# Local attention: two groups of heads issue their logits together, from different 32-partition rows

**Profiler page.** One profiled execution on the slowest core, in us unless ns is written; L12 is line 12 of the kernel. 1 busy time (PEld: TensorE's weight loads), 2 busy tenths in 40 slices (PEclk: granted clock), 3 DMA queues, 4 the chain that ended last, 5 costly groups with the idle time before them and its releaser, 6 DMA issues. The chain is left out here.

```text
span 2004.5 us, 47147 instructions
## 1 busy us (share of the span) xinstructions
PE 1800.8 (90%) x15172; PEld 1371.9 (68%) x15173; DVE 1654.3 (83%) x3678; ACT 1312.8 (65%) x3629; POOL 500.0 (25%) x669
## 2 busy tenths in 40 slices
PE   5878888888868999999999999999999999979997
PEld 2436666666656777777777777777777777767776
DVE  6887888888878999999999999999999999944445
ACT  1116667666736878778788787887878878743442
POOL 2133334333232121211211212112121121100552
PEclk9988999999968999999999999999999999989998
DMA  2015000000022211212112111121121211130224
GB/s 59 0 33 69 1 0 0 0 0 0 0 85 56 51 30 27 50 29 46 33 26 50 29 37 42 26 50 29 31 46 28 50 29 26 45 90 22 75 69 142
DMA packets 74742, 75.76 MB, mean 38 GB/s; under 512 B 15289, under 2 KB 67138, under 8 KB 70466
## 3 DMA queue, kind: packets, MB, share of 16 engines
q1 hardware_dynamic: 70338, 66.07, 14.5%
q0 software_dynamic: 4352, 9.05, 1.3%
HBM read 22.25 MB, written 18.25 MB: 20 GB/s over the span
## 5 line engine op out<-in xcount | busy, mean ns | idle before, releaser
L1284 DVE TENSOR_REDUCE smin<-psum 128x1 f32<-128x1024 f32 (+7 forms) x512 | 384.2, 750 | 27.2 <-PE psum L1153 23.0
L1366 ACT ACTIVATE prob_long<-psum,smin 128x1024 f32<-128x1024 f32 (+3 forms) x256 | 244.3, 954 | 177.5 <-DVE smin L1284 174.4
L1151 PE MATMUL psum<-ks,qs 128*128 128x512 f32 (+3 forms) x768 | 296.0, 385 | 14.3 <-ACT prob_long L1366 11.9
L655 ACT ACTIVATE prob<-psum,smin 128x128 f32<-128x128 f32 x512 | 183.2, 386 | 144.0 <-DVE smin L604 143.8
L1152 PE MATMUL psum<-ksw,qs 128*128 128x512 f32 (+3 forms) x768 | 257.0, 347 | 0.0
L1162 PE MATMUL psum<-ident,prob_long 128*128 128x128 f32 x1664 | 228.4, 275 | 1.2 <-ACT probT_long L1375 1.2
L802 POOL CAST ws<-wkh 128x128 fp32r<-128x128 f32 x33 | 9.9, 300 | 870.1 <-PE psum L1101 870.0
L1176 PE MATMUL psum<-probT_long,v 128*64 128x256 f32 (+1 forms) x1792 | 193.9, 367 | 0.4 <-ACT probT_long L1375 0.3
L1162 PEld LDWEIGHTS psum<-ident,prob_long 128*128 128x128 f32 x1664 | 177.8, 141 | 12.2 <-issue 10.8
L1292 DVE TENSOR_SCALAR prob_long<-prob_long,recip 128x1024 f32<-128x1024 f32 (+3 forms) x256 | 175.8, 687 | 9.0
L1151 PEld LDWEIGHTS psum<-ks,qs 128*128 128x128 f32 x768 | 145.1, 189 | 54.6 <-ACT prob_long L1366 34.3
(11 more groups left out here) (251 smaller groups left out, 4187.4 us busy)
## 6 DMA issues: line engine op xcount, KB each, us to landing
ksw<-ks SPq DMA_DIRECT2D x66, 512.0 KB, 5.4
rows_of_slots<-zero SPq DMA_DIRECT2D x9, 528.0 KB, 8.1
xg<-rows_of_slots SPq DMA_DIRECT2D x18, 264.0 KB, 2.8
rows<-rows_of_tokens SPq DMA_DIRECT2D x64, 64.0 KB, 5.1
yg<-results_of_tokens SPq DMA_DIRECT2D x16, 256.0 KB, 4.1
rows_of_tokens<-xn SPq DMA_DIRECT2D x8, 256.0 KB, 2.3
out_x<-x SPq DMA_DIRECT2D x8, 256.0 KB, 2.7
results_of_tokens<-ys,dest POOLq DMA_INDIRECT x72, 2.2
```

The lines of the kernel that those rows point to most:

```text
L655: last = nc.scalar.activation(prob[:, h, :], bS[g % 2][:, (h % Q4) * P:(h % Q4 + 1) * P], ACT.Exp, bias=smin[:, h:h + 1], scale=-1.0, accu ...
L1151: nc.tensor.matmul(bS[j % 2][:, o:e], qs[:, u, h, q], ks[:, u, h, o:e], start=True, stop=False, skip_group_check=True)
L1284: nc.vector.tensor_reduce(smin[:, j:j + 1], bS[j % 2][:, 0:(qt + 1) * P], AX.X, ALU.min).then_inc(smin_ready, 1)
L1366: nc.scalar.activation(prob[j % 2][:, j % NP // 2, 0:n], bS[j % 2][:, 0:n], ACT.Exp, bias=smin[:, j:j + 1], scale=-1.0, accum_out=sums[:, ...
```

**Starting point.**

- time, median of 3 runs (lowest to highest): 2003.02 us (2001.16 to 2005.84)
- time of the profiled execution: 2006.26 us
- its span: 2004.5 us
- PE busy: 1800.8 us (90%)
- DVE busy: 1654.3 us (83%)
- ACT busy: 1312.8 us (65%)
- POOL busy: 500.0 us (25%)
- logits matmuls of local attention (L743), first and last start: 151.1 and 548.7 us
- qe (L584), busy over the 32 tiles: 128.6 us

**Reference program.**

```python
B, N, C = x.shape
Dh = C // H                      # H = 16, Dh = 8
scale = Dh ** (-0.5)
pad = W // 2                     # W = 64
...
logits = jnp.einsum('bnqhd,bnkhd->bhnqk', qb, kn) * scale
...
win = (rel >= -pad) & (rel <= pad - 1)
...
logits = jnp.where(valid[None, None], logits, NEG)
attn_local = jax.nn.softmax(logits, axis=-1)
out_local = jnp.einsum('bhnqk,bnkhd->bnqhd', attn_local, vn).reshape(B, N, H, Dh)
...
xn = _layernorm(x, axis=-1)
x = x + _L0_attn_ref(xn, ...) + _L0_ffn_ref(xn, ...)
xn = _layernorm(x, axis=-1)
x = x + _L1_attn_ref(xn, ...) + _L1_ffn_ref(xn, ...)
```

**Change tried.** The queries are spread over four heads instead of sixteen: qe holds, for each h of a group, the head h of all four groups at once, each group's on its own 32 partitions (the mask qmask4 is the sum of the four groups' masks). The logits of a head are a matmul over 32 partitions, 32g to 32g+31. Two groups are issued together, in the slots 0 and 2, with their matmuls alternating between the two groups' rows and between two banks. There are four banks for logits; the output of the attention and the projection share a bank, and so do the values, the transposed global probabilities and the global logits. The global steps move: the logits from slot 1 to 2, the shift on VectorE from 1 to 2, the exponential from 2 to 3, the normalisation from slot 3 to slot 0 of the next tile, the transposes from 0 to 1, and the values' matmul from 2 to 3.

```diff
--- before.py
+++ after.py
@@ -234,11 +234,15 @@
     nc.gpsimd.tensor_copy(m.mask[W:P], bc(maskB[W:P], 1, 5)).then_inc(done, 1)
     pool.wait_ge(done, 14)
 
+    nc.gpsimd.tensor_tensor(m.qmask2[:], m.qmask[:, 0:2 * Q0], m.qmask[:, 2 * Q0:4 * Q0], ALU.add).then_inc(done, 1)
+    pool.wait_ge(done, 15)
+    nc.gpsimd.tensor_tensor(m.qmask4[:], m.qmask2[:, 0:Q0], m.qmask2[:, Q0:2 * Q0], ALU.add).then_inc(done, 1)
+    pool.wait_ge(done, 16)
     nc.gpsimd.memset(m.mask[0:W, 0, 0:W // 2], -MASKED).then_inc(done, 1)
     nc.gpsimd.memset(m.mask[W:P, 4, P - W // 2:P], -MASKED).then_inc(done, 1)
-    pool.wait_ge(done, 16)
+    pool.wait_ge(done, 18)
     nc.gpsimd.memset(m.vp[:], 0.0).then_inc(done, 1)
-    pool.wait_ge(done, 17)
+    pool.wait_ge(done, 19)
 
 
 def norm0_experts(core, io, m):
@@ -518,7 +522,7 @@
         vgT = sb("vgT", [P, B, H0, G0])
         vgw = sb("vgw", [P, B, 2, C])
         qt = sb("qt", [P, 2, P])
-        qe = sb("qe", [P, 2, H0, P])
+        qe = sb("qe", [P, 2, Q0, P])
         kw = sb("kw", [P, 2, KW])
         xw = sb("xw", [P, 2, KW])
         gmin = sb("gmin", [P, H0]); gsum = sb("gsum", [P, H0]); grec = sb("grec", [P, H0])
@@ -531,11 +535,12 @@
 
         (own, vg_done, vg_spread, vgw_done, vgw_out, front, v_done, vp_ready, sg_done, gs_ready,
          gexp_done, gpn_ready, gpT_done, gpT_ready, s_done, smin_ready, exp_done, recip_ready, p_ready, pT_done, pT_out, o_done,
-         oT_ready, y_done, x_done) = sems(
+         oT_ready, y_done, x_done, gsum_ready, grec_ready) = sems(
             nc, ctx, "own vg_done vg_spread vgw_done vgw_out front v_done vp_ready sg_done gs_ready "
             "gexp_done gpn_ready gpT_done gpT_ready s_done smin_ready exp_done recip_ready p_ready pT_done pT_out o_done "
-            "oT_ready y_done x_done")
-        bS, bP, bO, bV, bG, bY = core.bank[0:2], core.bank[2:4], core.bank[4], core.bank[5], core.bank[6], core.bank[7]
+            "oT_ready y_done x_done gsum_ready grec_ready")
+        bS, bP, bO, bV = core.bank[0:4], core.bank[4:6], core.bank[6], core.bank[7]
+        bY, bG = bO, bV
         FRONT = 4
         zero = sb("zero", [P, 8, ROW]); spare = sb("spare", [P, BLOCKS, ROW - C], I32)
         (zero_made, slots_zero, slots_spare) = sems(nc, ctx, "zero_made slots_zero slots_spare")
@@ -581,7 +586,7 @@
                 nc.gpsimd.tensor_copy(xw[:, u, :], m.xnT[:, wcols]).then_inc(front, 1)
                 nc.gpsimd.tensor_copy(qt[:, u, :], m.qT[:, cols]).then_inc(front, 1)
                 nc.gpsimd.tensor_copy(kw[:, u, :], m.kT[:, wcols]).then_inc(front, 1)
-                nc.gpsimd.tensor_tensor(qe[:, u, :, :], bc(m.qT[:, cols], 1, H0), bc(m.qmask[:], 2, P), ALU.mult).then_inc(front, 1)
+                nc.gpsimd.tensor_tensor(qe[:, u, :, :], bc(m.qT[:, cols], 1, Q0), bc(m.qmask4[:], 2, P), ALU.mult).then_inc(front, 1)
             nc.gpsimd.memset(zero[:], 0.0).then_inc(zero_made, 1)
             nc.gpsimd.iota(spare[:], [[P, BLOCKS], [0, ROW - C]], base=2 * T, channel_multiplier=1).then_inc(zero_made, 1)
             steps(pool, NT, step)
@@ -601,7 +606,7 @@
 
             def smallest(it, u, g):
                 dve.wait_ge(s_done, NG * it + g + 1)
-                nc.vector.tensor_reduce(smin[:, Q4 * g:Q4 * g + Q4], bS[g % 2][:].rearrange("p (h k) -> p h k", h=Q4), AX.X, ALU.min).then_inc(smin_ready, 1)
+                nc.vector.tensor_reduce(smin[:, Q4 * g:Q4 * g + Q4], bS[g][:].rearrange("p (h k) -> p h k", h=Q4), AX.X, ALU.min).then_inc(smin_ready, 1)
 
             def normalise(it, u, g):
                 hs = slice(Q4 * g, Q4 * g + Q4)
@@ -618,8 +623,10 @@
 
             def global_normalise(it):
                 dve.wait_ge(gexp_done, it + 1)
-                chain.link(nc.vector.tensor_reduce(gsum[:], gp[:], AX.X, ALU.add))
-                chain.link(nc.vector.reciprocal(grec[:], gsum[:]))
+                nc.vector.tensor_reduce(gsum[:], gp[:], AX.X, ALU.add).then_inc(gsum_ready, 1)
+                dve.wait_ge(gsum_ready, it + 1)
+                nc.vector.reciprocal(grec[:], gsum[:]).then_inc(grec_ready, 1)
+                dve.wait_ge(grec_ready, it + 1)
                 after(dve, gpT_done, it)
                 nc.vector.tensor_tensor(gpn[:].rearrange("p (h g) -> p h g", h=H0), gp[:], bc(grec[:], 2, G0), ALU.mult).then_inc(gpn_ready, 1)
 
@@ -636,14 +643,14 @@
                 old = entered(it, u, g, 1)
                 if live(old[0]):
                     normalise(*old)
-                if g == 1 and live(it):
+                if g == 2 and live(it):
                     global_shift(it)
                 if g == 2 and live(it - 2):
                     add(it - 2)
                 if g == 3 and live(it - 2):
                     emit_tile_stats(nc, core.x, m.st, it - 2)
-                if g == 3 and live(it):
-                    global_normalise(it)
+                if g == 0 and live(it - 1):
+                    global_normalise(it - 1)
             run(dve, slot, chain.start)
 
         @block.scalar
@@ -652,7 +659,7 @@
                 act.wait_ge(smin_ready, NG * it + g + 1)
                 after(act, pT_done, NG * (it - 1) + g + 1)
                 for h in range(Q4 * g, Q4 * g + Q4):
-                    last = nc.scalar.activation(prob[:, h, :], bS[g % 2][:, (h % Q4) * P:(h % Q4 + 1) * P], ACT.Exp,
+                    last = nc.scalar.activation(prob[:, h, :], bS[g][:, (h % Q4) * P:(h % Q4 + 1) * P], ACT.Exp,
                                                 bias=smin[:, h:h + 1], scale=-1.0, accum_out=sums[:, h:h + 1])
                 last.then_inc(exp_done, 1)
 
@@ -685,16 +692,16 @@
             def slot(it, u, g):
                 if g == 0 and live(it - 2):
                     keep_output(it - 2)
-                if g == 3 and live(it):
-                    keep_values(it, u)
+                if g == 2 and live(it - 1):
+                    keep_global(it - 1, 1 - u)
+                if g == 0 and live(it - 1):
+                    keep_values(it - 1, 1 - u)
                 if live(it):
                     exps(it, u, g)
                 old = entered(it, u, g, TURN)
                 if live(old[0]):
                     evict(*old)
-                if g == 0 and live(it - 1):
-                    keep_global(it - 1, 1 - u)
-                if g == 2 and live(it):
+                if g == 3 and live(it):
                     global_exp(it)
             run(act, slot, peel=4)
 
@@ -714,13 +721,13 @@
 
             def local_values(it, u):
 
-                after(pe, gpT_ready, it)
+                pe.wait_ge(gs_ready, it + 1)
                 for w in range(2):
                     last = nc.tensor.matmul(bV[:, w * C:(w + 1) * C], xw[:, u, w * W:w * W + P], m.wv[:], start=True, stop=True)
                 last.then_inc(v_done, 1)
 
             def global_logits(it, u):
-                after(pe, gs_ready, it)
+                after(pe, gpT_ready, it)
                 nc.tensor.matmul(bG[:, 0:H0 * G0], qt[:, u, :], kg[:, bass.ds(it // TB, 1)].rearrange("p b h g -> p (b h g)"),
                                  start=True, stop=True).then_inc(sg_done, 1)
 
@@ -731,18 +738,23 @@
                     last = nc.tensor.transpose(bV[:, f * P:(f + 1) * P], gpn[:, f * P:(f + 1) * P], core.ident[:])
                 last.then_inc(gpT_done, 1)
 
-            def logits(it, u, g):
-                if g == 0:
+            def logits(it, u, a):
+
+                if a == 0:
                     pe.wait_ge(front, FRONT * (it + 1))
-                after(pe, exp_done, NG * it + g - 1)
+                after(pe, exp_done, NG * (it - 1) + 2 * a + 2)
                 rows = m.mask[:, bass.ds((it // 2) % (TB // 2) + u, 1), :].broadcast_to([P, Q4, P])
-                nc.tensor.matmul(bS[g % 2][:].rearrange("p (h k) -> p h k", h=Q4), core.identb[:], rows, start=True, stop=False,
-                                 skip_group_check=True)
+                for g in (2 * a, 2 * a + 1):
+                    nc.tensor.matmul(bS[g][:].rearrange("p (h k) -> p h k", h=Q4), core.identb[:], rows, start=True, stop=False,
+                                     skip_group_check=True)
                 for h in range(Q4):
-                    for w in range(2):
-                        last = nc.tensor.matmul(bS[g % 2][w * W:(w + 1) * W, h * P:(h + 1) * P], qe[:, u, Q4 * g + h, w * W:(w + 1) * W],
-                                                kw[:, u, w * W:w * W + P], start=False, stop=True, skip_group_check=True)
-                last.then_inc(s_done, 1)
+                    for g in (2 * a, 2 * a + 1):
+                        part = slice(32 * g, 32 * g + 32)
+                        for w in range(2):
+                            last = nc.tensor.matmul(bS[g][w * W:(w + 1) * W, h * P:(h + 1) * P], qe[part, u, h, w * W:(w + 1) * W],
+                                                    kw[part, u, w * W:w * W + P], start=False, stop=True, skip_group_check=True)
+                        if h == Q4 - 1:
```

(19 more changed lines are left out.)

**Effect.** The edit cost 1.3% of the run time.

The changed kernel takes 2029.97 us (median of 4 runs, 2028.43 to 2033.38) against 2004.43 us before, measured beside it: ratio 1.0132, 95% interval 1.0112 to 1.0152. It is slower by 25.5 us. In the local attention, the time from the first to the last smin was 396.8 us (152.2 to 549.0) and is 423.1 us (149.4 to 572.5): 26.3 us more, so the whole loss lies in the stage that was changed.

What follows compares the result with a forecast made beforehand. No engine was full; the 32 local-attention tiles, with engines waiting for each other, set the time. Tiles of 10.1 us in place of 12.5 save 2.4 x 32 = 77 us: 2003 - 77 = 1926 us, range 1904 to 1958.

Steps and rivals of the forecast that it cites:

- I expect 10.1 us a tile: Local attention, each of 32 tiles: 10.1 us in place of 12.5, from three engines near 8.6 us plus handshakes.
- a microsecond or more of handshakes: Local attention, between TensorE, VectorE and ScalarE: waits added to busy times near 8.6 us to reach 10.1 us a tile.
- The stall: VectorE's gpn, started under GpSimd's 4.05 us qe: 2.5 us a tile lost, at most 1 us left after the change.
- The overlap of rows: TensorE's logits, 4.4 us a tile: matmuls on different 32-partition rows overlap and save about 2.2 us; otherwise nothing.
- The gain forecast for pairs: TensorE's logits: overlapped rows save about 2.2 us a tile, and four banks let a pair run ahead of the exponentials.
- The way to slower: Local attention: no row overlap, stall moving with gpn, one more eviction a tile; 2016 us, chance of slower 0.03.
- a stall that moves with gpn: VectorE, part of the slower case: the 2.5 us a tile lost at gpn stays when gpn moves a slot later.
- one more eviction in the chain from the shared small banks: Every tile's chain, part of the slower case: shared small banks add one 0.4 us eviction, 13 us in all.

**Why the prediction was wrong.**

The prediction was 1926 us, 77 us faster; measured were 2029.97 us, 25.5 us slower.

**The main cause of the outcome: the wait for gpn, the normalised global probabilities, at the head of TensorE's slot 1.** The change moves VectorE's gpn from slot 3 into slot 0 of the next tile, behind the first minimum and the last group's normalisation, and has TensorE ask for it first of all in slot 1. TensorE then stood idle 2.1 us in every tile, with the last transposes, the projection and the next logits behind it in program order. With nothing but this request put behind the transposes and the projection the kernel took 1954.64 us, 75.3 us less than the changed kernel and 2.4% less than the kernel before.

**Most of it was paid through the clock.** The granted clock from 200 to 500 us was 0.97 before and 0.76 after the change: before, it fell to 1.2 GHz five times in that stretch for about 4 us, after, in every tile and mostly for about 7 us. With the wait left where it is and filled with matmuls whose result is overwritten, the clock was 1.00 and the time 1975.79 us: of the 75.3 us that the place of the wait costs, about 54 us are the clock's. The other 21 us or so (1975.79 - 1954.64) are there at the full clock; that they are the ready work kept behind the wait is argued and was not shown apart. With the groups issued singly the wait was 0.9 us, the clock fell in every second tile, which took 12.7 us in place of 11.2, and the same move of the request took off 27.0 us and left every tile at 11.2. The Trainium skill ("TensorE: Matmul & The Clock Gate", section "HAM oscillation — how this bites in real kernels") describes a kernel whose TensorE waits in each round and starts each next one at the lower clock; this case's trace agrees that a fall comes back with the wait of every tile, with a pair of groups at 1.10 us in one half of a tile and 1.99 us in the other, but not on when: the work right behind a wait that ended at 209.52 us still ran at the full clock, and the fall came at 210.8 us.

**The step that failed: "I expect 10.1 us a tile".** It put the tile at the engines' busy times (8.5 to 10.7 us for TensorE, 7.8 for VectorE, 8.6 for ScalarE) and a microsecond or more of handshakes, a term that no run shows by itself, and it took TensorE's busy time at a clock of 0.97. Neither the order of the moved steps nor the clock had a term in it. The tile was 13.66 us in the middle of the stage: 11.55 us with the wait filled and the clock at 1.00, so about 2.1 us came with the low clock, and 10.84 us with the request moved, so 0.7 us more came with its place. The busy times were not what failed: with the request moved they were 8.5, 8.0 and 8.8 us a tile at a clock of 1.00. Less busy time on TensorE did not shorten the tile; together with the wait it lowered the clock.

**What was right.** The stall was read rightly: gpn fell from 2.91 to 0.42 us and qe from 4.05 to 1.04 us. With the row split put alone into the kernel before, nothing else changed, the time was 1951.64 us, 50.6 us less. The Trainium skill ("GPSIMD Engine Reference", section "1. Specifications") says that GpSimd shares its SBUF interfaces with VectorE and contends with its instructions of two SBUF inputs; the trace agrees, since gpn with both inputs in SBUF took 2.9 us under the long qe and 0.42 us in the changed kernel, where qe runs at another time, while the sum before it, gsum, with one input, took 0.40 us under the same long qe and 0.41 us in the changed kernel. The overlap of rows was also real: at the full clock 32 instructions on two groups' rows took 1.10 us, and 1.97 us with each matmul over all 128 partitions. The Trainium skill ("TensorE: Matmul & The Clock Gate", section "Part 3: Packing small matmuls — row/col tiling") has matmuls of different row groups overlap, and these two durations agree.

**What was too large even so.** The gain forecast for pairs was not there, although they took the work off TensorE. With gpn asked for last in slot 1, pairs gave 1954.64 us and single groups 1969.8, so pairing is worth 15.2 us; but the row split with the old slots and two logits banks, unpaired, takes 1951.64, the same within the spread between sets of runs. There TensorE was busy 294 of 300 us, with the pairs 235 of 300, and the tile was 10.44 us there and 10.84 with the pairs: what pairs freed on TensorE did not shorten the tile. It never came under 10.4 us in the mean of any run.

**The way to slower** that the prediction named, rows that do not overlap, a stall that moves with gpn, and one more eviction in the chain from the shared small banks, 2016 us in all, was not the one that came. The rows did overlap, and VectorE's stall under qe did not move with gpn, as gpn took 0.42 us; what grew was TensorE's wait for gpn, from 1.6 to 2.1 us a tile, and it was priced without the clock. Whether the shared banks cost something is open.

**What stays open.** How much wait and how little work together bring the clock down was not measured. With each logits matmul over all 128 partitions the kernel waited 1.9 us a tile at a clock of 0.94 (one run); with the shorter pairs it waited 2.1 us at 0.76. Nor is a wait the only thing that goes with the low clock: with the row split alone TensorE was busy from 153 to 191 us without a gap at a granted clock of 0.51, and the clock rose to 1.00 only then. The two kernels with single groups in the later slots showed the same for 28.0 and 27.5 us from about 153 us on. And 18.2 us between the kernel with single groups and the request moved (1969.8 us) and the row split alone (1951.64 us) are not assigned.

**What to carry to other kernels.**

When a step moves to another slot, write down for each engine what stands before the result's producer and what stands behind its consumer in program order; a consumer should ask for a late result only after the work that is ready. Work taken off TensorE can lower its clock if a wait stays in the loop, so check the granted clock of the stage, not only the busy times; filling the wait with matmuls whose result nobody uses shows in one run about what the clock costs. Take a change of several parts apart: here one part alone, the row split, gave 50.6 us, and the rest took it away.

**What the runs showed of the hardware.**

- Matmuls on different 32-partition rows into different banks ran side by side: 32 instructions in 1.10 us, against 1.97 us over full rows. Rows of one group alone gave nothing: 16 instructions took 1.09 us on 32 rows and on 128.
- A wait of 2.1 us in a tile of 13.66 us went with a clock of 0.76, and one of 1.9 us with longer matmuls around it with 0.94. In the kernel with the row split alone, without a wait, the clock was 1.00 from 200 to 500 us, but 0.51 from 153 to 191 us, though TensorE was busy all that time.
- A fall of the clock to 1.2 GHz for about 4 us made a tile 1.5 to 1.6 us longer: 12.7 us in place of 11.2, and 13.9 in place of 12.3.
- GpSimd's qe of 128x512 took 1.04 us by itself and 1.48 us where VectorE's product of prob and recip began just ahead of it (330.58 and 330.74 us, the product 0.74 us in place of 0.69): here the two slowed each other, where GpSimd's qe of 128x2048 had held up VectorE's gpn.
